# A decoder layer whose first product starts with its own weights, with the other weights split later

## Chip, cores and metric

The kernel runs on one core of one Trainium2 chip. The metric is the device time of one execution in microseconds; the profile is of one further execution of the same program.

## What is computed

One decoder layer on 16 items of 100 tokens, width 512, all in float32:

```python
x = layernorm(x + attn(x))        # 32 query heads, 8 key/value heads of 16, rotary positions, biases
x = layernorm(x + xattn(x, ctx))  # 16 heads of 32; causal mask; keys and values from ctx @ Wkv.T
x = layernorm(x + ffn(x))         # 8 experts, the best 2 of each token, gated by a softmax of two logits

# attn
Q, K, V = x @ Wq.T + bq, x @ Wk.T + bk, x @ Wv.T + bv
Q, K = rope(Q, K)                 # Q * cos + rot_half(Q) * sin, and the same for K
out = softmax(Q @ K.T / 4) @ V
return out @ Wo.T + bo
```

## The kernel before

**Precision.** Every large product is done in three passes of TensorE: an operand is held as a high part (a copy in the fp32r type) and a low part (the original minus the high part), and high x high, high x low and low x high are added in PSUM (lines 239 to 241). So each operand, weights too, is split: ScalarE copies the high part (`copy`, L505), VectorE subtracts the low part (`low_part`, L812). For x, the context and the keys GpSimd does the subtraction (L686, L746, L736).

**Pipeline.** The attention part is a software pipeline over the 16 items, written out by hand. Each engine has a function `step(it)`, called for `it` = 0 to 18. In one step item `a = it` gets its query, key and value products and the rotation, item `b = it - 1` its self-attention, item `c = it - 2` the output product of that, the first norm and the projections and scores of the cross-attention, item `d = it - 3` the rest of the cross-attention, item `e = it - 4` its routing to experts. Engines work strictly in the order of their program and meet only through semaphores. Behind the 19 steps come the expert products, 32 blocks of 128 rows, and the last norm.

**Start.** SyncE issues the loads in this order: x of item 0 (`xT_in`), the four chunks of the weights of queries, keys and values (`w_qkv`, each 128 rows of 768, into `landing["qkv"]`), ten constants (`ident`, `bias_qkv`, `cos_t`, `sin_t`, `bias_o`, `select_in`, two causal masks, `cross_select_in`, `route_in`, all counted by `const_loaded`), `xin` and `cT_in` of item 0, and the weights "o", "xkv", "xq". Then it waits for the low parts of all `w_qkv` chunks (`qkv_ready`), because "xo" lands in their place, loads "xo" and three small tables for the routing (L442), and then x of item 1. Loads of one issuing engine go through one queue.

ScalarE copies the high part of x, then of each chunk of `w_qkv` as it lands; it waits for all ten constants and makes seven copies of them (`ident_r`, `select`, ..., `route_r`), each counted by `const_ready`, as are ten fills by GpSimd. All four engines then wait for all 17 and for `const_loaded` at 160, before their step 0:

```python
                pe.wait_ge(const_ready, CONSTS)
                pe.wait_ge(const_loaded, 16 * 10)
```

TensorE's step 0 multiplies x by the four chunks (`project_chunk`, each after `qkv_ready` has reached its number, 6 matmuls per chunk), later turns the first half of the queries (`turn`, L1108, needs `ident_r`). VectorE adds the bias (L910, L912), multiplies by the sines (L922), GpSimd by the cosines (L727), VectorE adds (L925). ScalarE copies the high queries (`q_parts`), VectorE their low part. Then both engines, still in step 0, split "o", "xkv" and "xq" (ScalarE's loop is at the end of its step 0, lines 615 to 617, VectorE's at 939 to 941). Only ScalarE's step 1 makes the high parts of the keys (`k_parts`), which GpSimd subtracts (L736, two copies) and TensorE turns. Then follow on ScalarE the copy of the next item's x, of the turned queries (`qT`) and, when they are there, of the turned keys (`kT`), and TensorE makes the scores (L1118). "xo" is split in step 1, behind the first exponentials (L649). TensorE waits for the weights "o", "xkv" and "xq" in step 2 and for "xo" in step 3.

Of the kernel before, what the change touches and what calls it, by code (L numbers as in the profile page):

```python
# [40 lines left out]
CONSTS = 17  # L41
# [20 lines left out]
def build_decoder(nc, x, xT, ctxT, w_qkv, b_qkv, w_o, b_o, w_xkv, w_xq, w_xo, w_gate, w_exp, b_exp,  # L62
                  rope_cos, rope_sin, ident_c, select_c, causal_c, causal_t_c, cross_select_c, expert_ids_c, route_c, first_row_c,
                  plan_c, blank_c, spare_c, tokens_c, ew_rows, xg_rows, yt_rows, out):
    with ExitStack() as ctx:
# [6 lines left out]
        const_loaded = sem("const_loaded")  # L72
        const_ready = sem("const_ready")
# [323 lines left out]
        with nc.Block() as block:  # L397

            @block.sync
            def _(sp):  # L400
# [30 lines left out]
                for dst, src in ((ident, ident_c), (bias_qkv, b_qkv), (cos_t, rope_cos), (sin_t, rope_sin),  # L431
                                 (bias_o, b_o), (select_in, select_c), (causal_in, causal_c), (causal_t_in, causal_t_c), (cross_select_in, cross_select_c), (route_in, route_c)):
                    sp.dma_start(dst[:], src).then_inc(const_loaded, 16)
# [69 lines left out]
            def _(act):  # L503
# [16 lines left out]
                act.wait_ge(const_loaded, 16 * 10)  # L520
# [10 lines left out]
                def step(it):  # L531
                    a, b, c, d, e = it, it - 1, it - 2, it - 3, it - 4
                    if live(b):
                        act.wait_ge(roped, b + 1)
                        act.wait_ge(kt_done, b)
                        for dup in range(2):
                            copy(k_parts[:, 0, :, dup, :], qk[:, D:QKW].rearrange("t (h d) -> t h d", d=HD)).then_inc(k_high, 1)
                    if live(a) and a > 0:
                        split_x(a)
# [26 lines left out]
                    if live(b):  # L566
                        act.wait_ge(q1t_done, b + 1)
                        copy(qT[:, 1], G[1][:, 0:J * T].rearrange("p (j t) -> p j t", j=J)).then_inc(q1t_read, 1)
                        if b == B - 1:
                            act.wait_ge(kv_ready, B)  # L570
                            act.wait_ge(k_split, 2 * B)
                            act.wait_ge(q_split, B)
                            load_expert(0)
                            load_expert(1)
# [25 lines left out]
                    if live(b):  # L600
                        act.wait_ge(st_done, 2 * b + 1)
                        exp_self(0)
                    if it == 1:
                        split_weight("xo")
                        act.wait_ge(gate_loaded, 16 * 3)
                        copy(counts[:], first_in[:]).then_inc(counted, 1)
# [8 lines left out]
                    if it == 0:  # L615
                        for n in ("o", "xkv", "xq"):
                            split_weight(n)
# [65 lines left out]
            def _(pool):  # L683
# [17 lines left out]
                pool.wait_ge(const_loaded, 16 * 10)  # L701
                pool.wait_ge(const_ready, CONSTS)

                def step(it):
                    a, b, c, d, e = it, it - 1, it - 2, it - 3, it - 4
                    if live(c):
                        pool.wait_ge(ot_high, c + 1)
                        nc.gpsimd.tensor_tensor(oT_lo[:].rearrange("p c t -> p (c t)"), oT[:], oT_hi[:].rearrange("p c t -> p (c t)").bitcast(F32),
                                                ALU.subtract).then_inc(ot_split, 1)
# [98 lines left out]
            def _(dve):  # L808
# [12 lines left out]
                dve.wait_ge(const_ready, CONSTS)  # L821
                dve.wait_ge(const_loaded, 16 * 10)
# [47 lines left out]
                def step(it):  # L870
# [11 lines left out]
                    if live(d):  # L882
                        dve.wait_ge(pdx_done, d + 1)
                        dve.wait_ge(self_norm, min(c + 1, B))
                        v.reciprocal(xrecip[:], G[0][:, 0:XC * T]).then_inc(xrecip_done, 1)  # L885
                        dve.wait_ge(xrecip_done, d + 1)
                        dve.wait_ge(pvx_done, d + 1)
                        dve.wait_ge(ot_split, min(c + 1, B))
                        v.tensor_tensor(oxT[:], G[3][:, 0:XC * T], xrecip[:], ALU.mult).then_inc(cross_norm, 1)
                    if live(b):  # L890
                        dve.wait_ge(s_done, 2 * b + 1)
                        largest(row_of_strip[:, :, :, 0]).then_inc(s_max, 1)
                    if live(c):
# [45 lines left out]
                    if it == 0:  # L939
                        for n in ("o", "xkv", "xq"):  # L940
                            split_weight(n)
                    if it == 1:
                        split_weight("xo")
# [17 lines left out]
                    if live(d):  # L961
                        dve.wait_ge(ystats_done, d + 1)
                        v.bn_aggr(ymoments[:], ystats[:]).then_inc(ymom_done, 1)
                    if live(a):
# [128 lines left out]
            def _(pe):  # L1093
# [87 lines left out]
                pe.wait_ge(const_ready, CONSTS)  # L1181
                pe.wait_ge(const_loaded, 16 * 10)

                def step(it):
# [149 lines left out]
                    if live(c):  # L1334
                        pe.wait_ge(sx_max, c + 1)
                        for h in range(XC):
                            last = mm(SC[0][96:P, h * T:(h + 1) * T], xrow_max[:, h, :], ident[0:T, 0:T], start=True, stop=True)  # L1337
                        last.then_inc(mxt_done, 1)
                    if live(a):
# [140 lines left out]
```

## Time and profile before

| | us |
|---|---|
| three timed runs, median | 713.38 |
| three timed runs, lowest and highest | 710.47, 720.59 |
| the profiled execution's own time | 712.56 |
| its span, first to last instruction | 710.8 |

The profile's clock column is the granted clock of TensorE: 1.00 is 2.4 GHz, 0.50 is 1.2 GHz, other values are means over a stretch. PE is TensorE, DVE VectorE, ACT ScalarE, POOL GpSimd, SPq the queue of loads that SyncE issues. Times within the execution are counted from the start of the span.

### The profile page before, as it was taken

How to read it: one execution, taken by the hardware profiler on the slowest of the kernel's cores; microseconds unless marked ns; L12 is line 12 of the kernel's file. 1: busy time of each engine (PE TensorE's matmuls, PEld its weight loads, DVE VectorE, ACT ScalarE, POOL GpSimd, SP SyncE). 2: the span in 40 equal slices, each digit the busy share in tenths (PEclk: the TensorE clock that was granted, in tenths of full speed). 3: DMA queues.
4: the chain of work that ended last, by engine and by line, in shares of the span. 5: the costliest groups of instructions: out<-in, count | busy, mean ns of one | idle time of the engine just before them, and what ended most of it. 6: DMA issues, size and time to landing. Idle time of an engine off the chain costs nothing.

```text
span 710.8 us, 14809 instructions
## 1 busy us (share of the span) xinstructions
PE 612.0 (86%) x5571; PEld 441.4 (62%) x5571; DVE 468.8 (66%) x877; ACT 289.6 (41%) x535; POOL 297.8 (42%) x339
## 2 busy tenths in 40 slices
PE   0479999999999999999999999998977789999700
PEld 0355666776767667676676767766655567888500
DVE  2555676787777777787777877876655384555345
ACT  3323444425555354553545544254321232333214
POOL 1132232343452655535456353332221465676524
PEclk9866999999999999999999999998995799999955
DMA  8300310132223435143360430127069566554296
GB/s 255 134 24 15 119 29 5 24 99 56 67 102 128 147 106 203 64 166 148 96 216 25 146 146 25 29 98 296 26 267 426 171 200 202 167 169 164 106 341 212
DMA packets 40807, 96.32 MB, mean 136 GB/s; under 512 B 16377, under 2 KB 16762, under 8 KB 37378
## 3 DMA queue, kind: packets, MB, share of 16 engines
q1 hardware_dynamic: 33954, 63.44, 27.1%
q0 software_dynamic: 5632, 15.16, 6.2%
q10 hardware_dynamic: 1152, 16.78, 5.8%
q8 instruction: 46, 0.75, 0.4%
q14 instruction: 23, 0.19, 0.1%
HBM read 60.15 MB, written 39.26 MB: 140 GB/s over the span
## 4 chain that ended last, share of the span: by engine, by line
PE 72%; POOL 9%; DVE 5%; issue 3%; DMA 2%; ACT 2%; SPq 1%; ACTq 0%; POOLq 0%
PE banks L239 15%; PE banks L240 14%; PE banks L241 14%; POOL w_landing L743 5%; PE banks L1098 4%; PE banks L1134 3%; PE banks L1108 3%; POOL xg_rows L758 2%; PE banks L1118 2%; PE banks L1204 2%; PE banks L1365 2%; PE banks L1128 2%; PE banks L1124 2%; PE banks L1211 2%; PE banks L1161 1%
## 5 line engine op out<-in xcount | busy, mean ns | idle before, releaser
L829 DVE TENSOR_REDUCE row_max<-banks 100x16 fp32r<-100x1600 f32 x32 | 58.3, 1821 | 19.3 <-PE banks L1118 19.3
L239 PE MATMUL banks<-w_qkv_hi,xT_hi 128*100 128x512 f32 (+1 forms) x128 | 46.4, 362 | 17.4 <-ACT route_r L505 17.4
L239 PE MATMUL banks<-ew,xsT_hi 128*128 x128 | 54.1, 423 | 1.1 <-POOL columns L779 0.4
L736 POOL TENSOR_TENSOR k_parts<-qk,k_parts 100x128 fp32r<-100x128 f32 x32 | 17.5, 568 | 87.7 <-ACT k_parts L505 87.7
L885 DVE RECIPROCAL recip<-banks 128x400 f32<-128x400 f32 x16 | 42.5, 2658 | 16.8 <-PE banks L1204 16.8
L240 PE MATMUL banks<-ew,xsT_hi 128*128 x128 | 51.2, 400 | 0.0
L241 PE MATMUL banks<-ew,xsT_lo 128*128 x128 | 51.2, 400 | 0.0
L649 ACT ACTIVATE probs<-banks 100x800 f32<-100x800 f32 x64 | 50.0, 835 | 2.1 <-PE banks L1128 1.1
L675 ACT ACTIVATE ys<-ys,gate 128x512 f32<-128x512 f32 x32 | 23.2, 724 | 67.1 <-DVE ys L1072 64.8
L727 POOL TENSOR_TENSOR rot_c<-qk,cos_t 100x640 f32<-100x640 f32 x16 | 25.5, 1592 | 58.6 <-DVE qk L910 38.9
L789 POOL DMA_INDIRECT yt_rows<-ys,target x32 | 31.3, 979 | 37.9 <-ACT ys L675 37.3
L240 PE MATMUL banks<-w_qkv_lo,xT_hi 128*100 128x512 f32 (+1 forms) x128 | 45.1, 352 | 0.0
L241 PE MATMUL banks<-w_qkv_hi,xT_lo 128*100 128x512 f32 (+1 forms) x128 | 44.8, 350 | 0.0
L770 POOL TENSOR_TENSOR ys<-xs,w_landing 128x512 f32<-128x512 f32 x32 | 41.3, 1291 | 5.2 <-DMA xs<-xg_rows 4.3
L960 DVE RECIPROCAL recip<-banks 128x400 f32<-128x400 f32 x16 | 42.3, 2642 | 0.6 <-PE banks L1134 0.6
L1059 DVE TENSOR_TENSOR xsT_lo<-banks,xsT_hi 128x512 fp32r<-128x512 f32 x32 | 22.0, 689 | 24.4 <-ACT xsT_hi L505 24.4
L553 ACT ACTIVATE xprobs<-banks 100x800 f32<-100x800 f32 x32 | 25.1, 835 | 29.5 <-PE banks L1161 29.5
L1072 DVE TENSOR_TENSOR ys<-banks,ys 128x512 f32<-128x512 f32 x32 | 22.1, 691 | 22.6 <-PE banks L241 22.5
L239 PEld LDWEIGHTS banks<-w_qkv_hi,xT_hi 128*100 128x100 f32 x128 | 22.3, 174 | 23.4 <-ACT route_r L505 17.4
L743 POOL TENSOR_TENSOR w_landing<-w_landing 128x2048 fp32r<-128x2048 f32 x8 | 36.5, 4567 | 0.2
L829 DVE TENSOR_REDUCE xrow_max<-banks 100x16 f32<-100x1600 f32 x16 | 29.2, 1826 | 9.1 <-PE banks L1150 9.1
L505 ACT ACTIVATE mask_max<-banks 32x400 fp32r<-32x400 f32 x16 | 7.9, 496 | 64.9 <-PE banks L1337 64.9
(229 smaller groups left out, 1705.5 us busy)
## 6 DMA issues: line engine op xcount, KB each, us to landing
ew_rows<-w_landing SPq DMA_DIRECT2D x16, 1024.0 KB, 5.8
ew<-ew_rows ACTq DMA_DIRECT2D x8, 2048.0 KB, 13.2
xs<-xg_rows SPq DMA_DIRECT2D x32, 264.0 KB, 2.9
w_landing<-in_w_exp SPq DMA_DIRECT2D x8, 1024.0 KB, 5.6
xT_in<-in_xT SPq DMA_DIRECT2D x16, 200.0 KB, 4.2
xin<-in_x SPq DMA_DIRECT2D x16, 200.0 KB
first<-yt_rows SPq DMA_DIRECT2D x12, 256.0 KB, 5.5
second<-yt_rows SPq DMA_DIRECT2D x12, 256.0 KB, 5.6
```

The costliest lines, as they stand in the source:

```text
L239: nc.tensor.matmul(out, a_hi, b_hi, start=first, stop=False)
L240: nc.tensor.matmul(out, a_hi, b_lo, start=False, stop=False)
L241: return nc.tensor.matmul(out, a_lo, b_hi, start=False, stop=last)
L649: nc.scalar.activation(probs[:, 4 * gh + 2 * pair:4 * gh + 2 * pair + 2].rearrange("k s j q -> k s (j q)"), scores4[:, 2 * pair:2 * pair + ...
L727: nc.gpsimd.tensor_tensor(rot_c[:].rearrange("t (h d) -> t h d", d=HD), qk[:].rearrange("t (h d) -> t h d", d=HD), cos_t[:].unsqueeze(1).t ...
L743: nc.gpsimd.tensor_tensor(part.bitcast(F32R), part, high_part.bitcast(F32), ALU.subtract).then_inc(ew_low, 1)
L770: nc.gpsimd.tensor_tensor(ys[i % 4][:], xs[i % 3][:, 0:D], bias[:, bass.ds(e, 1), :].rearrange("p o d -> p (o d)"), ALU.add)\
L789: nc.gpsimd.indirect_dma_start(out=yt_rows, out_offset=bass.IndirectOffsetOnAxis(ap=target[:, i % 4:i % 4 + 1], axis=0), in_=ys[i % 4][:], ...
L829: return v.reduce_max(dst, scores4.rearrange("q s (j k) -> q s j k", j=J), AX_X)
L885: v.reciprocal(xrecip[:], G[0][:, 0:XC * T]).then_inc(xrecip_done, 1)
L960: v.reciprocal(recip[:], G[2][:, 0:J * T]).then_inc(recip_done, 1)
L1098: last = nc.tensor.transpose(bank[:, k * T:(k + 1) * T], tok[:, k * P:(k + 1) * P], ident[0:T, 0:T])
```

## The change

SyncE issues `bias_qkv`, `cos_t` and `sin_t` between the second and the third chunk of `w_qkv`, with a semaphore of their own (`rope_loaded`); the other seven constants follow the last chunk as before. TensorE, VectorE and GpSimd no longer wait for all constants ahead of step 0: VectorE and GpSimd wait for `rope_loaded` there; the full wait stands on TensorE ahead of the first turn of the queries, on VectorE ahead of the values' bias add at the end of step 0, on GpSimd at the start of step 1. ScalarE's waits stay. The splits of "o", "xkv", "xq" and "xo" move: "o" to step 1 (ScalarE behind the high keys, VectorE ahead of its first maximum), "xkv" to step 1 (ScalarE behind the copy of the second half of the turned queries, VectorE behind the first maximum), "xq" to the place in step 1 where "xo" was, "xo" to the same place in step 2.

```diff
@@ SyncE
                 for k in range(KC):
                     sp.dma_start(landing["qkv"][:, k], chunked(w_qkv)[:, k]).then_inc(qkv_loaded[k], 16)
-                for dst, src in ((ident, ident_c), (bias_qkv, b_qkv), (cos_t, rope_cos), (sin_t, rope_sin),
-                                 (bias_o, b_o), (select_in, select_c), (causal_in, causal_c), (causal_t_in, causal_t_c), (cross_select_in, cross_select_c), (route_in, route_c)):
+                    if k == 1:
+                        for dst, src in ((bias_qkv, b_qkv), (cos_t, rope_cos), (sin_t, rope_sin)):
+                            sp.dma_start(dst[:], src).then_inc(rope_loaded, 16)
+                for dst, src in ((ident, ident_c), (bias_o, b_o), (select_in, select_c), (causal_in, causal_c), (causal_t_in, causal_t_c), (cross_select_in, cross_select_c), (route_in, route_c)):
                     sp.dma_start(dst[:], src).then_inc(const_loaded, 16)
@@ ScalarE
-                act.wait_ge(const_loaded, 16 * 10)
+                act.wait_ge(const_loaded, 16 * 7)
...
                             copy(k_parts[:, 0, :, dup, :], qk[:, D:QKW].rearrange("t (h d) -> t h d", d=HD)).then_inc(k_high, 1)
+                        if b == 0:
+                            split_weight("o")
                     if live(a) and a > 0:
                         split_x(a)
...
                         copy(qT[:, 1], G[1][:, 0:J * T].rearrange("p (j t) -> p j t", j=J)).then_inc(q1t_read, 1)
+                        if b == 0:
+                            split_weight("xkv")
...
                         exp_self(0)
+                    if it == 2:
+                        split_weight("xo")
                     if it == 1:
-                        split_weight("xo")
+                        split_weight("xq")
...
-                    if it == 0:
-                        for n in ("o", "xkv", "xq"):
-                            split_weight(n)
@@ GpSimd
-                pool.wait_ge(const_loaded, 16 * 10)
-                pool.wait_ge(const_ready, CONSTS)
+                pool.wait_ge(rope_loaded, 16 * 3)
 
                 def step(it):
                     a, b, c, d, e = it, it - 1, it - 2, it - 3, it - 4
+                    if it == 1:
+                        pool.wait_ge(const_loaded, 16 * 7)
+                        pool.wait_ge(const_ready, CONSTS)
@@ VectorE
-                dve.wait_ge(const_ready, CONSTS)
-                dve.wait_ge(const_loaded, 16 * 10)
+                dve.wait_ge(rope_loaded, 16 * 3)
...
+                    if it == 1:
+                        split_weight("o")
                     if live(b):
                         dve.wait_ge(s_done, 2 * b + 1)
                         largest(row_of_strip[:, :, :, 0]).then_inc(s_max, 1)
+                    if it == 1:
+                        split_weight("xkv")
...
-                    if it == 0:
-                        for n in ("o", "xkv", "xq"):
-                            split_weight(n)
                     if it == 1:
+                        split_weight("xq")
+                    if it == 2:
                         split_weight("xo")
...
+                    if a == 0:
+                        dve.wait_ge(const_ready, CONSTS)
+                        dve.wait_ge(const_loaded, 16 * 7)
@@ TensorE
-                pe.wait_ge(const_ready, CONSTS)
-                pe.wait_ge(const_loaded, 16 * 10)
...
+                    if a == 0:
+                        pe.wait_ge(const_ready, CONSTS)
+                        pe.wait_ge(const_loaded, 16 * 7)
                     if live(a):
                         pe.wait_ge(q_split, a + 1)
```

## Rows read from the trace of the kernel before

**Rows 1.** The page, section 4: the chain that ended last, by engine.

```profile
PE 72%; POOL 9%; DVE 5%; issue 3%; DMA 2%; ACT 2%; SPq 1%; ACTq 0%; POOLq 0%
```

**Rows 2.** TensorE's waits, 0 to 110 us: engine, line, waited for: total us, times, longest.

```profile
PE banks L239 <- ACT route_r L505: 17.4, 1, 17.4
PE banks L1108 <- POOL k_parts L736: 6.2, 1, 6.2
PE banks L1108 <- DVE q_parts L812: 5.8, 1, 5.8
...
PE banks L1146 <- ACT xqT_hi L505: 1.5, 1, 1.5
```

**Rows 3.** TensorE's waits from 110 to 480 us, same columns.

```profile
PE banks L239 <- POOL cT_lo L746: 2.0, 8, 0.3
```

**Rows 4.** Timeline of ScalarE, 0 to 60: start us, us, what [idle before <-releaser].

```profile
9.36 0.84 ACT L505 ACTIVATE w_qkv_hi<-w_landing 128x768 fp32r<-128x768 f32 x1 [0.49 <-DMA w_landing<-in_w_qkv]
10.81 0.84 ACT L505 ACTIVATE w_qkv_hi<-w_landing 128x768 fp32r<-128x768 f32 x1 [0.61 <-DMA w_landing<-in_w_qkv]
...
28.54 0.63 ACT L505 ACTIVATE q_parts<-qk 100x512 fp32r<-100x512 f32 x1 [11.15 <-issue]
29.07 1.89 ACT L505 ACTIVATE w_o_hi<-w_landing 128x2048 fp32r<-128x2048 f32 x1
...
33.62 0.49 ACT L505 ACTIVATE k_parts<-qk 100x128 fp32r<-100x128 f32 x2
34.02 0.52 ACT L505 ACTIVATE xT_hi<-xT_in 128x400 fp32r<-128x400 f32 x1
...
38.38 0.50 ACT L505 ACTIVATE kT<-banks 128x400 fp32r<-128x400 f32 x1 [3.46 <-PE banks L1108]
```

**Rows 5.** Timeline of VectorE, 0 to 60.

```profile
11.69 0.96 DVE L812 TENSOR_TENSOR w_qkv_lo<-w_landing,w_qkv_hi 128x768 fp32r<-128x768 f32 x1 [0.49 <-ACT w_qkv_hi L505]
24.37 0.29 DVE L910 TENSOR_TENSOR qk<-banks,bias_qkv 100x128 f32<-100x128 f32 x1 [11.73 <-PE banks L241]
```

**Rows 6.** Timeline of GpSimd, 0 to 60.

```profile
33.99 3.21 POOL L736 TENSOR_TENSOR k_parts<-qk,k_parts 100x128 fp32r<-100x128 f32 x2 [6.75 <-ACT k_parts L505]
```

**Rows 7.** Timeline of TensorE, 0 to 60.

```profile
17.44 0.75 PE L239 MATMUL banks<-w_qkv_hi,xT_hi 128*100 128x512 f32 x1 [17.44 <-ACT route_r L505]
...
19.48 0.63 PE L239 MATMUL banks<-w_qkv_hi,xT_hi 128*100 128x512 f32 x1
...
39.03 0.91 PE L1118 MATMUL banks<-kT,qT 32*100 32x100 f32 x16 [0.69 <-ACT kT L505]
```

**Rows 8.** DMA issues to 30 us; the small tables' first; the second x load, with landing.

```profile
w_landing<-in_w_qkv SPq DMA_DIRECT2D x4, 384.0 KB, 6.6
...
bias_qkv<-in_b_qkv SPq DMA_DIRECT2D x1, 300.0 KB
...
L442 SPq DMA_DIRECT2D gate_in<-in_w_gate x1: 3338/3338/3338, 13.9 to 13.9; - x1
...
L406 SPq DMA_DIRECT2D xT_in<-in_xT x1: 433/433/433, 20.5 to 20.5; - x1
...
DMA to landing us min/median/max: 6.4/6.4/6.4
```

**Rows 9.** Timelines of ScalarE and VectorE in the third step.

```profile
78.86 0.60 ACT L505 ACTIVATE xk_tok<-banks 100x512 f32<-100x512 f32 x1 [0.60 <-PE banks L241]
79.60 1.56 ACT L649 ACTIVATE probs<-banks 100x800 f32<-100x800 f32 x2
...
81.59 0.57 DVE L812 TENSOR_TENSOR xqT_lo<-banks,xqT_hi 128x400 fp32r<-128x400 f32 x1 [2.61 <-ACT xqT_hi L505]
```

**Rows 10.** Stretches: busy us (count) per engine, granted clock, DMA share, GB/s.

```profile
39.03:55.60 16.57, 13.44 (x104) 9.06 (x104) 9.06 (x9) 6.47 (x10) 2.25 (x2) 0.71 0.10 26
55.60:68.30 12.70, 11.99 (x59) 7.55 (x60) 6.55 (x5) 3.39 (x9) 4.30 (x5) 0.56 0.10 20
68.30:83.00 14.70, 13.16 (x116) 9.39 (x114) 9.40 (x14) 7.64 (x15) 4.74 (x7) 1.00 0.06 16
```

More of the change, by code:

```diff
@@ L72, in build_decoder @@
         const_loaded = sem("const_loaded")
+        rope_loaded = sem("rope_loaded")
         const_ready = sem("const_ready")
```

## Prediction

> **What bounds the kernel now.** I read the page first, then TensorE's waits by stage, then the engines' own timelines of the stages with waits. The page gives TensorE 72% of the chain that ended last [rows 1]. Its waits are not spread evenly. From 110 to 480 us the only group of waits is 2.0 us in eight [rows 3], so whatever the change does there is free or costs TensorE work directly. Up to 110 us there are three large ones: 17.4 us before the first product, 5.8 before the first transposition of the queries, 6.2 before that of the keys [rows 2]. That is nearly 30 us in which the only engine that matters is idle, and all three lie where the diff works. The first product starts at 17.44, as the last constant copy on ScalarE (route_r) ends; the second comes when the queries are split; the third when GpSimd has split the keys. The start is thus a chain of small steps on four engines, and a gain there shifts everything behind it, because the stages behind it are ordered by the same semaphores and TensorE-bound.
>
> **First product earlier.** It needs x (long split) and, chunk by chunk, the high and low halves of its weights. ScalarE copies the third chunk at 9.36 and the last at 10.81; VectorE's last low half starts at 11.69 and takes 0.96, so it stands at 12.65 [rows 4, 5]. 17.44 - 12.65 = 4.8 us is pure wait for constants. In addition the first three chunks can now be multiplied while later ones arrive; a chunk costs TensorE 2.04 us at the start (17.44 to 19.48) [rows 7]. What the order of loads adds: 300 KB of bias and two small tables now go ahead of the last two chunks of 384 KB [rows 8]. The last chunk came 10.81 - 9.36 = 1.45 us behind the third [rows 4], so 300 KB at that rate are 1.1 us, and with the tables I say 1.2. Bounds: 0 (the chunk's slowest share runs where little of the bias goes) to 1.9 (the bias weighs as much as 500 KB at that rate). I take 1.2, the value nearest to rows. Low half of the last chunk: 13.85; product done 2.04 later, 15.9, and VectorE's bias add at 16.1 instead of 24.37 [rows 5]: 8.3 us earlier. The product runs in pieces and so its last chunk won't find the higher clock that the second half of the old one had; this is in the 2.04.
>
> The Trainium skill ("DMA: Bandwidth & Descriptors", the part on why a DMA increments its semaphore by 16) says that a transfer of 100 partitions runs on 10 of the 16 engines, one of 128 on all. By that the bias is 30 KB on each of ten engines against 24 KB for a chunk, and the delay would be 1.25 x 1.45 = 1.8 us, an estimate from the page. The rows here don't separate engines. The result below wouldn't move, as another landing covers it.
>
> **Query step.** From bias add to queries split nothing changes in kind: copy of the high queries at 28.54 - 8.3 = 20.2. The constants that the transposition needs are copied by 17.4 [rows 2]; the moved waits on TensorE, VectorE (before the values' bias add) and GpSimd (start of the second step) are reached at 20 to 22 and cost nothing; if constants came over 4 us later TensorE's transposition, with all its later work, would wait for them.
>
> **Key step.** Here the second edit works. Now ScalarE runs three weight splits between the queries' copy (28.54) and the keys' (33.62): 29.07 to 33.62, 4.55 us [rows 4]. They go behind, so the keys are copied 0.53 us behind the queries, at 20.8, and GpSimd takes them at 21.2. Its two low halves took 3.21 us [rows 6], which gives 24.4, transposed 1.1 later, 25.5. But the first scores also need ScalarE's copies of the turned queries and keys, and between them and the keys' copy stand, in program order, the split of "o" (1.8 us, 21.2 to 23.0) and the copy of the next item's x. That one had its data long ago in the old order: it was issued at 20.5 and took 6.4 us to land, 26.9, and was used at 34.02 [rows 4, 8]. In the new order ScalarE is there at 23.0 and has to wait. This is the new wait that I expect: 3.9 us on ScalarE, and behind it are queued the copies of the turned queries and keys, on which TensorE waits. From 26.9: x copy 0.42, queries' copy 0.44, keys' copy at 27.85; the old distance from the keys' copy (38.38) to the scores (39.03) is 0.65 [rows 4, 7]. Scores at 28.5 instead of 39.03: **10.5 us** earlier. The saving at the product (8.3) plus the removed splits (4.55) less the new wait is what this comes to; the product could slip by 3 us and the 10.5 would stand.
>
> SyncE: the load of "xo" waits for the last low half, so its issue goes from 12.65 to about 13.85, and the small tables and x of the next item are queued behind it. The first of these tables held SyncE for 3.3 us [rows 8], so the queue's backlog, not SyncE's order, sets when x is taken: cost 0. If that cover is gone it is 1.2 us later, and the scores gain 9.3.
>
> **Splits in their new places.** "o" on VectorE (about 23.1 to 25.4) is done before the first scores give it a maximum to take. "xkv" goes in the stretch in which TensorE projects and VectorE has nothing else. "xq" takes the place of "xo" in the second step, same size, same cost. "xo" goes to the third step, and there it isn't free: between the first exponentials and the second ScalarE waits 0.60 us for the query projection; the second start at 79.60, and behind them TensorE loses 1.5 us for the copy of the turned cross queries [rows 2, 9]. 1.8 us more on ScalarE there, of which its idle time takes 0.6 and the waits between exponentials another 0.2 to 0.3, leave **0.95 us** on the path. Bounds 0.5 and 1.8. VectorE's 2.3 us of it fit in the 2.6 us that it waits there.
>
> **Clock.** Between 39.03 and 55.6 the granted clock averages 0.71, from 55.6 to 68.3 0.56, then 1.00 [rows 10]: mostly 1.2 GHz, then 2.4. The same work shifted may meet the two levels otherwise. Before 55.6 the lower level holds 0.29/0.5 = 58% of 16.6 us, 9.6 us; a quarter of it moved either way, 2.4 us, halves or doubles the work in it and is worth about 1.2 us. Once more in the next stretch, and again where the pipeline runs out. Together -2.5 to +2.5; I take 0, as rows speak for neither.
>
> **Sum** against the profiled execution, 712.56 (span 710.8 and 1.8 around it): 10.5 - 0.95 = 9.6 us, 703.0. The median of the three runs is 0.8 higher, so I say **703.8**, -1.3%. The runs shown lie between 710.47 and 720.59, and about 2% is what a measurement of this kernel can tell from no change; my gain is inside that.
>
> **Rivals.**
> A: the landing of the next x doesn't bind (it comes by 23, or another order of landings). Then keys turned at 25.5, copied, scores at 26.2: 12.8 us, less 0.95 = 11.9, time 701.5; with bias costing nothing another 1.2, 700.3. With a kind clock that passes 2% (699.1). For: landing in this backlog depends on one slow share. Against: 26.9 was measured with the same bytes ahead of it. 0.14, and 0.09 of it under 699.1.
> B: slower. The shifted chain leaves TensorE in pieces through the third step, so that it stays at 1.2 GHz for the stretch that ran from 68.3 to 83 with 13.2 us of work at 1.00 [rows 10]. That doubles: +13.2, less 9.6, 717.0. It decides when over 9.6/13.2, 73%, of that work runs at the lower level. Against it: the projections from 63.5 on run without a gap and the level rose within them; they are there in the new order too. The skill ("TensorE: Matmul & The Clock Gate", part 1) has activity release the throttle, which by itself says that pieces stay slow: it agrees with the old product, slow at first. 0.04.
> C: the change doesn't do what it says: the first product goes early, but the next step waits for constants or weights all the same, or the freed time ends in queues of the start. Time 713 (709 to 715). Against: constants were there at 17.4, weights are not on this path. 0.06.
> Forecast: 0.76.
>
> **Range.** Scores' gain 9.3 to 12.0, less 0.5 to 1.8, clock 2.5 either way in part, and the 0.8 of the median's own scatter and more: 698.5 to 709.0. Faster by over 2%: 0.11 (0.09 from A, 0.02 of the forecast with all bounds kind). Slower by over 2%: 0.03, part of B with a scatter on top. Within: 0.86.
>
> **What the next profile would show.** TensorE's first wait is about 7 us, with the first product in four pieces ended near 16. ScalarE's copy of the keys stands right behind that of the queries, near 21. ScalarE's next wait is for the DMA of x, until about 27; if it is on TensorE or GpSimd instead, rival A holds. First scores near 28.5. In the third step, the wait before the cross scores grows from 1.5 to about 2.5. From 100 us on the page is as before, shifted. I'm wrong if the start gains less than 8 or over 13 us, or if the steps behind it change their own length by more than 2 us.

## The result and the profile after

The changed kernel takes **701.06 us** (median of 4 runs, 699.16 to 705.10) against 711.92 before (4 runs): ratio **0.9843**, 95% interval 0.981 to 0.9876. The forecast was 703.8. Run again on another occasion it gave 0.987 (0.9829 to 0.9912). The gain is real and below 2%. The profiled execution took 700.26 us, its span 698.5. (Runs over 1.5% above the fastest of their kernel are left out of all ratios; one profile below, that of the product alone, is of such a run.)

TensorE's waits up to 100 us answer to [rows 2]; engine, line, waited for: total us, times, longest. Lines of the code have moved (L505 is now L508, L1118 L1131, L1108 L1121, L1146 L1159, L1098 L1111).

```profile
PE banks L240 <- DVE w_qkv_lo L820: 6.8, 1, 6.8
PE banks L1131 <- ACT kT L508: 5.8, 2, 5.1
PE banks L1121 <- DVE q_parts L820: 5.8, 1, 5.8
...
PE banks L1159 <- ACT xqT_hi L508: 1.3, 1, 1.3
...
PE banks L1111 <- ACT xk_tok L508: 0.9, 1, 0.9
```

The 17.4 us for constants have become 6.8 us for the first weight chunk. The wait for queries is unchanged at 5.8. The 6.2 us for GpSimd's halves of the keys are gone, and 5.1 us for `kT`, ScalarE's copy of the turned keys, stand in their place. Where those come from is seen on ScalarE, which answers to [rows 4]; start us, us, what, idle before it:

```profile
8.71 0.84 ACT L508 ACTIVATE w_qkv_hi<-w_landing 128x768 fp32r<-128x768 f32 x1 [1.88 <-DMA w_landing<-in_w_qkv]
9.91 0.85 ACT L508 ACTIVATE w_qkv_hi<-w_landing 128x768 fp32r<-128x768 f32 x1 [0.35 <-DMA w_landing<-in_w_qkv]
...
17.36 0.63 ACT L508 ACTIVATE q_parts<-qk 100x512 fp32r<-100x512 f32 x1 [2.63 <-issue]
17.89 0.49 ACT L508 ACTIVATE k_parts<-qk 100x128 fp32r<-100x128 f32 x2
18.29 1.89 ACT L508 ACTIVATE w_o_hi<-w_landing 128x2048 fp32r<-128x2048 f32 x1
24.41 0.54 ACT L508 ACTIVATE xT_hi<-xT_in 128x400 fp32r<-128x400 f32 x1 [4.23 <-DMA xT_in<-in_xT]
24.86 0.49 ACT L508 ACTIVATE qT<-banks 128x400 fp32r<-128x400 f32 x1
25.24 0.50 ACT L508 ACTIVATE kT<-banks 128x400 fp32r<-128x400 f32 x1
```

The keys' copy stands right behind the queries', as forecast, and ScalarE then waits 4.23 us for the DMA of the next item's x. The copies that TensorE needs are queued behind that wait. When that x lands goes back to SyncE, which issues one load after the other:

```profile
11.78 0.38 SPq L403 DMA_DIRECT2D w_landing<-in_w_xo  x1
12.20 2.38 SPq L445 DMA_DIRECT2D gate_in<-in_w_gate  x1
14.63 2.66 SPq L445 DMA_DIRECT2D ids<-in_expert_ids  x1
17.33 0.50 SPq L445 DMA_DIRECT2D ranks<-in_first_row  x1
17.88 8.67 SPq L407 DMA_DIRECT2D xT_in<-in_xT  x2
```

"xo" goes out as the last low part of the first weights stands (10.79 + 0.96 = 11.75), three small tables then occupy SyncE until 17.88, and x is used 6.5 us after its issue (the last line holds two issues of x, the first at 17.88). TensorE's own timeline shows how the first product went and when the first scores (L1131) begin:

```profile
6.79 0.72 PE L240 MATMUL banks<-w_qkv_hi,xT_hi 128*100 128x512 f32 x1 [6.79 <-DVE w_qkv_lo L820]
...
8.16 0.41 PE L240 MATMUL banks<-w_qkv_hi,xT_hi 128*100 128x256 f32 x1
8.37 0.41 PE L241 MATMUL banks<-w_qkv_lo,xT_hi 128*100 128x256 f32 x1
...
9.65 0.58 PE L242 MATMUL banks<-w_qkv_hi,xT_lo 128*100 128x512 f32 x1
10.07 0.28 PE L240 MATMUL banks<-w_qkv_hi,xT_hi 128*100 128x256 f32 x1
10.19 0.28 PE L241 MATMUL banks<-w_qkv_lo,xT_hi 128*100 128x256 f32 x1
...
12.81 0.28 PE L242 MATMUL banks<-w_qkv_hi,xT_lo 128*100 128x256 f32 x1
18.86 1.06 PE L1121 MATMUL banks<-ident_r,q_parts 100*128 100x100 f32 x4 [5.77 <-DVE q_parts L820]
...
25.88 0.91 PE L1131 MATMUL banks<-kT,qT 32*100 32x100 f32 x16 [5.11 <-ACT kT L508]
```

The two traces laid side by side, start times in us of the same instruction (kernel before, changed kernel, difference): bias add 24.37, 13.19, 11.2; first scores 39.03, 25.88, 13.15; turning the first maxima 48.15, 33.85, 14.3; context keys of the third step 59.63, 45.39, 14.2; its second scores 70.52, 57.10, 13.4; cross scores 81.61, 68.83, 12.8; second scores of the fourth step 99.08, 88.16, 10.9; first expert block 559.56, 547.22, 12.3; end of the span 710.8, 698.5, 12.3. So 13 to 14 us are won in the first 34 us, and three steps change it afterwards. The clock rises at another point of the third step (0.8 lost). The cross scores come 0.6 later; this is the xo split, as two experiments below show. And 1.9 are lost just behind: 0.3 in a gap among the scores of the fourth step, 0.94 us instead of 0.64, the rest where the granted clock is down behind it, from 81.7 to 85.1. The difference is still 10.9 at 490 us (490.40 against 479.51, turning the maxima of the last of the 16 items), and 1.4 come back between there and the expert blocks, where the pipeline runs out. From 100 to 468 us TensorE waits 1.9 us in eight waits, as in [rows 3].

### The profile page after: what moved, and what is told of

Same layout as the page of the kernel before. It is cut to its first block, busy times and chain, and to the rows that moved or that the text cites. A ratio compares the mean times of both kernels' runs of the same rounds, so it can differ in the third digit from the quotient of the medians.

```text
span 698.5 us, 14810 instructions
## 1 busy us (share of the span) xinstructions
PE 611.4 (88%) x5571; PEld 440.8 (63%) x5571; DVE 469.3 (67%) x877; ACT 289.7 (41%) x535; POOL 296.4 (42%) x339
## 4 chain that ended last, share of the span: by engine, by line
PE 72%; POOL 9%; DVE 6%; DMA 4%; issue 3%; ACT 3%; SPq 2%; ACTq 0%; POOLq 0%
PE banks L240 15%; PE banks L241 14%; PE banks L242 14%; POOL w_landing L751 5%; PE banks L1147 4%; PE banks L1111 4%; PE banks L1121 3%; POOL xg_rows L766 2%; PE banks L1131 2%; PE banks L1214 2%; PE banks L1378 2%; PE banks L1141 2%; PE banks L1137 2%; PE banks L1221 2%; PE banks L1174 2%
## 5 line engine op out<-in xcount | busy, mean ns | idle before, releaser
L836 DVE TENSOR_REDUCE row_max<-banks 100x16 fp32r<-100x1600 f32 x32 | 58.3, 1821 | 17.9 <-PE banks L1131 17.9
L892 DVE RECIPROCAL recip<-banks 128x400 f32<-128x400 f32 x16 | 42.5, 2658 | 17.1 <-PE banks L1214 17.1
L744 POOL TENSOR_TENSOR k_parts<-qk,k_parts 100x128 fp32r<-100x128 f32 x32 | 15.6, 510 | 83.6 <-ACT k_parts L508 83.6
L722 POOL TENSOR_TENSOR norms<-norms,columns 100x1 f32<-100x1 f32 x16 | 3.0, 190 | 76.2 <-DVE norms L911 76.2
L508 ACT ACTIVATE mask_max<-banks 32x400 fp32r<-32x400 f32 x16 | 8.0, 497 | 64.9 <-PE banks L1347 64.9
## 6 DMA issues: line engine op xcount, KB each, us to landing
ew<-ew_rows ACTq DMA_DIRECT2D x8, 2048.0 KB, 12.8
```

What stands on the lines that cost most here:

```text
L836: return v.reduce_max(dst, scores4.rearrange("q s (j k) -> q s j k", j=J), AX_X)
```

## The experiments

Every kernel is compared with the kernel before, run on the same chip in between.

**The changed kernel again.**

> The changed kernel once more, unaltered, to have it on the same chip as its parts. Mine: 0.984 of before (11 us faster), the first scores 26 to 28.5 us into the span, ScalarE waiting 2 to 5 us for the DMA of the next x. The landings of the weights and of x differ between executions (the last weight chunk at 10.8 in the profile of before, at 9.9 in that of after, though 300 KB more went ahead of it), so the start may differ by 1 to 3 us. Rival (the gain is a chance of landings): the ratio comes back near 1.0.

Measured: 704.35 against 713.64, ratio 0.987 (0.9829 to 0.9912). Last weight chunk at 10.18, x at 24.95 after a wait of 3.71, first scores at 26.42. The gain repeats; this execution had a longer stretch at the lower clock, below.

**The first product alone.** The splits go back to their old places:

```diff
+                    if it == 0:
+                        for n in ("o", "xkv", "xq"):
+                            split_weight(n)
                     if it == 1:
-                        split_weight("xq")
-                    if it == 2:
                         split_weight("xo")
```

(and the same on ScalarE; "o" and "xkv" removed from step 1).

> The first product early and the rotation constants between the chunks, but all weight splits where they were before. Mine: product ended at 13 to 16 instead of 24; then ScalarE splits o, xkv and xq ahead of the keys and may have to wait until xq has landed (about 22), so keys copied near 24.5 instead of 17.9 in the changed kernel, first scores near 30.5 instead of 39.0; 8 us less than before, ratio 0.989. The xo split stays in the second step and the third step is as before. Rival 1 (the product alone makes the whole gain): ratio 0.984. Rival 2 (the splits do, as the product's gain ends in a wait for landings): above 0.995.

Measured: 705.55, ratio 0.9862 (0.9812 to 0.9912). First scores at 27.82, earlier than I had said: ScalarE didn't have to wait for xq.

```profile
17.32 0.63 ACT L508 ACTIVATE q_parts<-qk 100x512 fp32r<-100x512 f32 x1 [3.23 <-issue]
17.86 1.89 ACT L508 ACTIVATE w_o_hi<-w_landing 128x2048 fp32r<-128x2048 f32 x1
...
22.40 0.49 ACT L508 ACTIVATE k_parts<-qk 100x128 fp32r<-100x128 f32 x2
23.80 0.54 ACT L508 ACTIVATE xT_hi<-xT_in 128x400 fp32r<-128x400 f32 x1 [0.90 <-DMA xT_in<-in_xT]
```

The interval holds both my number and the first rival's, so the time doesn't decide between them. Its runs scatter from 699.85 to 713.13, and the profiled one is the 713.13; why is seen below. The trace does decide: the old order of splits costs 14.66 us from the bias add (13.16) to the first scores (27.82), as it does in the kernel before.

**The splits alone.** All constants are still waited for; only the `split_weight` calls move, as in the change.

> The kernel before with only the splits moved; all waits for constants and the order of loads as before. Mine: product ended at 22 to 24, keys copied right behind the queries (29 instead of 33.6), x long landed, first scores near 34.5: 4.5 us earlier, less 0.6 to 0.9 in the third step for the xo split: 3.5 to 4 us less than before, ratio 0.995. Rival 1 (all gain from the product): 1.001. Rival 2 (all from the splits): 0.984.

Measured: 708.81 (12 runs), ratio 0.9931 (0.9905 to 0.9957). Both rivals fall: 1.001 and 0.984 lie outside. Mine was 0.995; the size was short by 1.4 us. ScalarE in it:

```profile
27.21 0.63 ACT L505 ACTIVATE q_parts<-qk 100x512 fp32r<-100x512 f32 x1 [10.56 <-issue]
27.74 0.49 ACT L505 ACTIVATE k_parts<-qk 100x128 fp32r<-100x128 f32 x2
28.14 1.90 ACT L505 ACTIVATE w_o_hi<-w_landing 128x2048 fp32r<-128x2048 f32 x1
29.94 0.52 ACT L505 ACTIVATE xT_hi<-xT_in 128x400 fp32r<-128x400 f32 x1
30.37 0.48 ACT L505 ACTIVATE qT<-banks 128x400 fp32r<-128x400 f32 x1
30.75 0.49 ACT L505 ACTIVATE kT<-banks 128x400 fp32r<-128x400 f32 x1
```

Nothing waits, x having landed. Bias add 23.05, first scores 31.39: 8.34 us, against 14.66 in the old order (39.03 - 24.37). The new order is worth **6.3 us** at the start where x is there.

**The next x loaded ahead of the other weights.**

```diff
                 load_ctx(0)
+                load_xT(1)
                 for n, src, _, _ in weights[1:-1]:
...
-                    if it + 1 < B:
+                    if 0 < it < B - 1:
                         load_xT(it + 1)
```

> The changed kernel, with the load of the second item's x issued ahead of the weights o, xkv, xq and xo instead of behind them. It lands near 12 to 14 instead of 24.4. Mine (x's landing is what the start now waits for): ScalarE's wait for it goes, first scores at 22 instead of 25.9, 4 us less than the changed kernel, ratio 0.978 to before. Rival (GpSimd's halves of the keys, or the weight o, which ScalarE splits ahead of x, come last instead): less than 1 us gained, and TensorE's wait before the first scores stays near 5 us with another releaser.

Measured: 699.65, ratio 0.9815 (0.9772 to 0.9858). The forecast wait is what the start had waited for:

```profile
19.41 0.63 ACT L509 ACTIVATE q_parts<-qk 100x512 fp32r<-100x512 f32 x1 [2.47 <-issue]
19.95 0.49 ACT L509 ACTIVATE k_parts<-qk 100x128 fp32r<-100x128 f32 x2
20.35 1.90 ACT L509 ACTIVATE w_o_hi<-w_landing 128x2048 fp32r<-128x2048 f32 x1
22.15 0.52 ACT L509 ACTIVATE xT_hi<-xT_in 128x400 fp32r<-128x400 f32 x1
```

ScalarE goes from o to x without a gap. x itself was issued at 8.88 and took 8.2 us, so it landed at 17.1 and not at 12 to 14, still 5 us before ScalarE reached it. First scores at 23.59 and not at 22, since in this execution the weights landed late (last chunk 11.98, bias add 15.25); from bias add to scores it is 8.34, as with the splits alone. The whole time is 2 to 4 us under the changed kernel by the ratios, where I had 4; the two intervals overlap, so it is the trace that settles the mechanism.

**The bias and tables behind all four chunks** (`if k == KC - 1:` instead of `if k == 1:`).

> The changed kernel, with the bias and the rotation tables loaded behind all four weight chunks instead of between the second and the third. Mine: the last chunk lands up to 1.2 us earlier, the bias still comes in time (the first bias add is 3 us behind the last chunk), and the end doesn't move, since the start waits for the landing of the next x: ratio 0.984 to 0.988, as the changed kernel. Rival (the order of these loads matters, by the bias on the queue): 1 to 2 us less.

Measured: 702.79, ratio 0.985 (0.9812 to 0.9889): no gain. The last two chunks are there at 7.41 and 8.68 instead of 8.71 and 9.91, which is the 1.2 us that I had put on the three loads, but in one pair of executions, and landings scatter by more. Over all thirteen profiles the gap between the copies of the second and the third chunk is 1.3 us on average (1.1 to 1.6) in the five with nothing loaded between them and 2.9 (1.8 to 3.7) in the eight with the three loads there: 1.6 us. The bias add comes at 13.89, no earlier, since TensorE and not the landing is the limit here: it multiplies without a gap from 6.75, and its matmuls of 256 columns start 0.21 us apart until 12.38, where those of the profile of after start 0.12 apart from 10.07 on. ScalarE waits 3.76 us for x in any case.

**ScalarE's halves of xq and xo in the second step**, behind xkv, first with x early:

```diff
                         if b == 0:
-                            split_weight("xkv")
+                            for n in ("xkv", "xq", "xo"):
+                                split_weight(n)
...
-                    if it == 2:
-                        split_weight("xo")
                     if it == 1:
-                        split_weight("xq")
```

> The load of x ahead of the weights, and in addition ScalarE's high parts of xq and xo made in the second step behind that of xkv, where it waits 5 us for the maxima; VectorE's low parts stay. It takes 1.8 us of ScalarE out of the third step and 1.8 out of the stretch between the exponentials of the second. Mine: TensorE's waits of 0.9 and 1.3 us ahead of the cross scores of the third step become 1.5 in all, 0.6 less, and up to 1 us more in the second step where the sums wait for the second exponentials: 1 to 1.5 us less than with x alone early, ratio 0.979. Rival (VectorE's low parts come last in these places): no gain over x alone, 0.9815.

Measured: 698.93, ratio 0.9805 (0.9767 to 0.9843), in an execution with late landings again (last chunk 13.08). The interval holds both my 0.979 and the rival's 0.9815, so the time doesn't decide. In the trace the wait before the cross scores of the third step is 1.53 us and the one ahead of the turned cross queries is gone: 1.5 in all, as forecast. The same edit with x where it was:

> The changed kernel with only ScalarE's high parts of xq and xo moved to the second step, behind that of xkv; x is loaded where it was. Mine (the xo split costs 0.64 us in the third step, as the stretch from its second scores to the cross scores was 11.73 us in both profiles of the changed kernel and 11.1 where the split is elsewhere): that stretch is 11.1 again, 0.6 us less in all, ratio 0.983 to 0.986, not told from the changed kernel. Rival (more ScalarE work in the second step delays the maxima's copy): the second step is longer by 0.5 us or more and nothing is gained.

Measured: 701.03, ratio 0.9833 (0.9801 to 0.9865). From the second scores of the third step to its cross scores it takes 11.73 us with xo split there (57.10 to 68.83; 59.08 to 70.81 in the repetition), 11.07 with xo split in the second step (59.66 to 70.73), 11.09 before. So xo costs **0.65 us** there, and the edit gets it back. That is too little for the whole time to show. The rival falls: from the first scores to the second scores of the third step it takes 31.18 us (28.48 to 59.66), against 31.22 in the profile of after.

**Ten matmuls in the waits of the third step.**

```diff
+                def keep_busy(n):
+                    pe.wait_ge(xv_copied, 1)
+                    for _ in range(n):
+                        mm(G[2][0:T, :], x1T_hi[:, 0, :], w_hi["qkv"][:, 0, 0:D], start=True, stop=True)
...
+                        if k == KC // 2 and it == 2:
+                            keep_busy(4)
                         if k == KC // 2 and live(c):
                             pe.wait_ge(xq_copied, c + 1)
...
+                    if it == 2:
+                        keep_busy(6)
                     if live(c):
                         pe.wait_ge(xqt_high, c + 1)
```

> The changed kernel with ten matmuls of 128x512 added in the third step, whose results nobody reads, four in the wait of 0.9 us ahead of the turned cross queries, six in the 1.3 us ahead of the cross scores. They test what sends the granted clock to 0.50 for 3 to 24 us behind the third step in some executions (at 81.7 in the profile of after, at 70.8 in its repetition). Mine (that wait does): no such stretch between 60 and 100 us, 1 to 4 us less in most executions, ratio 0.980 to 0.984, and less scatter. Rival (the clock goes its own way, or goes by another wait): the stretches stay, and the time is that of the changed kernel or 0.2 to 0.5 us more.

Measured: 701.59, ratio 0.9822 (0.9782 to 0.9862). Stretches of the product-alone kernel, of the repeated changed kernel and of this one; columns as in [rows 10] (length, busy us per engine, then granted clock, DMA share, GB/s):

```profile
60.70:72.50 11.80, 10.26 (x88) 7.32 (x87) 7.82 (x11) 7.43 (x15) 3.66 (x5) 1.00 0.06 18
72.50:96.40 23.90, 23.90 (x192) 15.12 (x191) 10.21 (x7) 4.71 (x10) 2.77 (x4) 0.50 0.27 92
96.40:100.00 3.60, 3.60 (x33) 2.78 (x32) 1.90 (x4) 0.00 (x0) 1.15 (x3) 1.00 0.00 0
```

```profile
59.00:70.80 11.80, 9.66 (x85) 6.75 (x83) 8.84 (x11) 8.15 (x14) 3.31 (x3) 1.00 0.06 18
70.80:77.60 6.80, 6.79 (x47) 3.22 (x48) 2.93 (x4) 0.95 (x4) 1.41 (x3) 0.50 0.45 148
```

```profile
60.00:72.00 12.00, 12.00 (x96) 8.35 (x95) 9.03 (x11) 8.33 (x14) 3.39 (x4) 1.00 0.05 18
72.00:96.00 24.00, 23.99 (x272) 16.91 (x272) 19.10 (x20) 9.04 (x18) 8.29 (x10) 1.00 0.31 100
```

In the product-alone kernel TensorE is busy for all of 23.9 us and does 192 matmuls, at 1.2 GHz; in the filled one it does 272 in 24. In the stretches of 11.80 us ahead of the fall of the clock it had waited 1.5 and 2.1 us in all (11.80 less 10.26 and 9.66), in the filled one not at all, and the clock stays at 1.00. The time is 1.5 us (0.9822 to 0.9843) to 3.4 (to 0.987) under the changed kernel, within both intervals, so a gain by the fill is not shown. Nor is the scatter less, as I had expected: its six runs go from 695.85 to 703.35, those of the repetition from 702.45 to 706.28. The profiled one is the 703.35, the longest of the six, with no fall of the clock behind the third step, but with its first scores at 28.63.

**All of it together**: x early, the high halves early, and the fill.

> x early, the high parts of xq and xo early and the ten added matmuls together. Mine: the three gains add up: 4, 1 and 2 us under the changed kernel, ratio 0.976. Rival (the fill only fills what the early high parts have shortened, and now delays): like x and high parts early without it, or 0.5 to 1 us over it.

Measured: **696.54**, ratio **0.9764** (0.9729 to 0.98), the fastest of all, 2.4% under before; its interval ends below those of both measurements of the changed kernel, which begin at 0.981 and 0.9829. That the three gains add up is not shown by it: its interval overlaps that of the same kernel without the fill (0.9805, 0.9767 to 0.9843), and neither of the two profiles with x early alone or with the high parts has a fall of the clock that the fill could take away. First scores at 22.92; TensorE has no gap from 54 to 95:

```profile
54.00:95.00 41.00, 40.99 (x401) 28.87 (x401) 30.53 (x34) 20.10 (x39) 12.50 (x16) 1.00 0.19 64
```

**The fill in the kernel before, and the kernel before a second time.**

> The kernel before with the ten matmuls added in its third step, where it waits 1.5 us ahead of the cross scores. Mine (waits there send the clock down in some executions, whatever the start does): median 1 to 3 us under before, ratio 0.996 to 0.999, none of the long executions of 716 and over. Rival (only the change's longer wait does it): no difference, 1.000, with the same scatter as before.

> The kernel before again, unaltered, for a second profile of it. Mine: first scores at 39 whatever the landings were (the last chunk between 10 and 13), since constants at 15.5 to 17.5 set the start: within 2 us. The landing of the second item's x between 24 and 27 without effect. Rival: the start moves with the landings as much as in the changed kernel.

Measured: the fill 711.96, ratio 0.9987 (0.9965 to 1.0008), lowest and highest of 12 runs 709.67 and 713.71. The runs of before beside it reach from 709.15 to 723.11, 5 of 23 over 716. In these 12 runs the fill had none of the long ones. Of the 31 runs without it (8 more are of the next experiment) 6 are over 716, and 12 drawn at random from all 43 would hold none of these about one time in eight. It hardly moves the middle: the interval holds the rival's 1.000. Of the ten profiled executions without the fill seven have the lower clock for 3.4 to 24 us somewhere between 70 and 97 us, one of them of the unaltered kernel before (82.1 to 88.9); none of the three filled ones has. This fits the waits of the third step as the cause, but does not show it: the three unfilled ones without a fall had such waits too (1.5 us in the profile of before, 0.9 and 1.3 with x early), and in the profile of after the clock falls at 81.7, behind a later gap of 0.94 us. What the lower clock costs is clearer. From the first scores to the end of the span the six profiles without such a stretch take 671.3 to 673.9 us, the seven with one 672.6 (3.4 us of it) to 683.5 (24 us, the product alone).

The unaltered kernel before took 711.90. The two further profiles of the old start gave first scores at 38.15 and, with the fill, at 36.30, against 39.03: 2.7 us apart, more than my 2. The last constant copy began at 16.93 and at 14.63, against 17.04, so the old start moves with its landings too, as the rival had it. From bias add to scores it is 14.66 in all three.

## Why the prediction came out

**The first product.** I had the bias add at 16.1; it came at 13.19. Two terms were off. I took the landings of one execution as given plus 1.2 us; the 1.2 is near what the runs show (1.2 in one pair, 1.6 on average), but landings differ by more than that from one execution to the next: the last chunk was copied at 9.5, 9.9, 10.2, 12.7 and 12.9 in five profiles with the same order of loads. And I wrote that in pieces the product "won't find the higher clock". In the profile of after it did, at 10.07, at the end of the second chunk: matmuls of 256 columns start 0.12 us apart instead of 0.21, though the profile's clock column reads 1.00 from 6 us on, at the slow matmuls too. That step failed. In the profile with the fill it held, with matmuls 0.21 apart to the end of the product: last chunk copied at 12.91, bias add at 17.70, 4.8 us on, where after needed 3.3. The Trainium skill ("TensorE: Matmul & The Clock Gate", Part 1) has activity release the throttle; the trace agrees in that the matmuls became fast within the product, pieces or not.

**The new wait.** It is the step on which the sum rested, and the profile shows it as written: ScalarE at the copy of x with nothing to do for 4.23 us (forecast 3.9), the turned queries and keys behind it. It set the start in every profile of the changed kernel's order of splits with x loaded last: the scores follow the x copy by 1.47 us (24.41 to 25.88; 24.95 to 26.42; 27.01 to 28.48; 27.17 to 28.63). With x loaded early the wait is gone.

**What sets the landing of x.** Here a step of mine failed. I wrote that the queue's backlog and not SyncE's order sets when x is taken, and that the product could slip by 3 us and the gain would stand. In all ten profiles with x in its old place it lands 6.4 to 6.7 us after SyncE issues it, and SyncE issues it behind "xo", which waits for the last low part, and behind the three tables. From the end of that low part to the copy of x it is 12.7, 12.9, 12.5 and 12.4 us in four profiles with the changed kernel's order of loads. So the start does slip with the weights: bias adds from 13.19 to 17.70 went with first scores from 25.88 to 28.63, while the wait shrank only from 4.2 to 2.4 us. Counted so, the forecast's own last low part at 13.85 gives 26.3 to 26.8, near its 26.9; in the profile of after that part stood at 11.75.

One sentence of the forecast also doesn't add up: 8.3 + 4.55 less the whole new wait of 3.9 would be 9.0 and not 10.5. Only 2.3 us of the wait lengthened the path (12.8 of rival A less 10.5), the rest lay beside GpSimd's halves of the keys and their turning. The 10.5 itself was worked out from the landing and stands.

**Size at the start.** First scores at 28.5 forecast, 25.9 measured, 28.5 and 28.6 in two other executions. The 10.5 us compare with 13.15 between the two profiles, which is over the 13 that I had named as the mark of being wrong. Over all five profiles with x loaded last, one of them with the bias behind the weights, it is 25.88, 26.42, 26.11, 28.48 and 28.63 against 39.03, 38.15 and 36.30: means 27.1 and 37.8, **10.7 us**, with so few profiles known to about 1 us either way. So the new wait and the mean were right, and the pair of profiles was a lucky one; the term mis-sized was the landing of x, 26.9 forecast, 24.4 in this execution.

**Key step.** I took GpSimd's two halves of the keys at 3.21 us, as in [rows 6]. They took 1.18 in the new order, where VectorE no longer makes its big splits beside them. It didn't show in the time, since the landing of x covered it, and these 2.0 us less leave ScalarE's own copies to set the end of the step, so that the new order is worth 6.3 us and not 4.55 where nothing covers it.

**Constants, SyncE, the other splits.** The moved waits cost nothing: ScalarE's last constant copy began at 14.37, the queries' turn at 18.86. x of the next item was issued at 17.9 rather than 20.5, 6.1 us behind the last low part instead of 7.9, as "xo" and the first table held SyncE for 2.8 us instead of 4.5; so the cost of SyncE's order was 0 against before, though its order is what sets the landing. "o", "xkv" and "xq" were hidden. xo cost 0.65 where I had 0.95 with bounds of 0.5 and 1.8; the waits ahead of the cross scores grew from 1.5 to 2.2 in all, where I had 2.5.

**Clock.** I took 0 with 2.5 either way. Between the two profiles it gave 1.1 in the second step (13.15 to 14.3), took 0.8 in the third and 1.6 in the fourth, and about 1.4 came back at the end: 0.1 in sum. I had not seen that a kernel can lose far more behind its third step from one execution to the next, as the 713 of the product-alone kernel shows. That the sum is near 0 is luck: the single terms are 0.8 to 1.6.

**Sum.** 10.7 - 0.65 = 10.0 from the means; measured 10.9 (711.92 - 701.06) and 9.3 in the repetition. The forecast was 9.6. Rivals: B, that TensorE stays at 1.2 GHz in the third step, happened in no profile: the level rose in that step in all of them. The 24 us of the product-alone kernel and the shorter stretches, of the kernel before too, begin within 0.4 us of that step's cross scores or behind them. A, without the wait for x, is the experiment with x early: 699.65 measured, 701.5 to 700.3 forecast; but its start was worth more than A had it, 8.34 us from bias add to scores and not 10.1. C fell.

## What to carry to other kernels

When a wait is taken off the start, walk on in program order on the engine that gains, and ask of each instruction when its input lands in the old trace, not when it is used: an instruction that had its data for 7 us in the old order can be the next wait. Ask also what the issue of that load waits for: here x hung, through SyncE's order, on the very weights that were made early. Read such a start as a fixed distance from one event (here 14.66 or 8.34 us from the bias add, or 1.47 from x), since landings scatter by 3 us between executions and two profiles compare luck as well as order. And when the next landing binds, move that load ahead of the bulk that nobody needs yet.

## What the runs showed of the hardware

GpSimd's two subtractions of 100x128 took 3.21 us (22.77 to 25.98) beside VectorE's subtractions of 128x1024 and 128x2048 (21.99 to 25.67), and 1.18 us where only the first 0.45 us fell beside one of 100x512 (18.02 to 18.71); here in the product-alone kernel and in the changed one:

```profile
22.77 3.21 POOL L741 TENSOR_TENSOR k_parts<-qk,k_parts 100x128 fp32r<-100x128 f32 x2 [6.74 <-ACT k_parts L508]
```

```profile
18.26 1.18 POOL L744 TENSOR_TENSOR k_parts<-qk,k_parts 100x128 fp32r<-100x128 f32 x2 [2.20 <-ACT k_parts L508]
```

The Trainium skill ("GPSIMD Engine Reference", Specifications) says that GpSimd shares its SBUF interfaces with VectorE and that VectorE's instructions with two SBUF inputs contend; VectorE's and GpSimd's subtractions all have two. The traces agree: a factor of 2.7, and VectorE's subtraction of 128x2048 beside them took 2.54 us instead of 2.29.

With the same order of loads the last weight chunk came between 9.5 and 12.9 us, and the second x between 23.8 and 27.2. SyncE needed 1.8 to 3.8 us to issue a load of 16 KB (`gate_in`) in this backlog and 0.4 us to issue x. And a clock that fell behind waits of 0.9 to 1.5 us came back only after 3.4 to 24 us, though TensorE worked all that time (23.90 of 23.90 us in the longest); such stretches and long runs go together in these profiles, but I didn't profile the longest runs of the kernel before.
